# One ring of three PSUM banks for pass-1 scores, transposed maxima, queries and values

## The chip, the cores and the metric

The kernel runs on one core of a Trainium2 chip. The core has five engines, each of which executes its own instruction stream in order and meets the others at semaphores: TensorE (PE; its weight loads, PEld, are listed apart from its matmuls), VectorE (DVE), ScalarE (ACT), GpSimd (POOL) and SyncE (SP, which here only issues DMAs). PE writes its results to PSUM, which has eight banks of 512 float32 values per partition; DVE and ACT read them there. The metric is the device time of one execution in microseconds.

## The reference

The input is 16 graphs of 512 nodes with 128 features. A graph attention layer comes first, with a residual; then a feed-forward block with attention, also with a residual. All is float32. The part that this change touches is the attention of the second block, for each of 16 batches and 4 heads, with 4 experts a head and a head width of 32:

```
q = jnp.einsum('bnsd,neod->bneso', sx, wq)
k = jnp.einsum('bnsd,nod->bnso', sx, wk)
v = jnp.einsum('bnsd,nod->bnso', sx, wv)
scores = jnp.einsum('bnesd,bntd->bnest', q, k) * d ** 0.5 + causal
att = jax.nn.softmax(scores, axis=-1)
qkv = jnp.einsum('bnest,bntd->bnesd', att, v)
```

Then follow a gate over the experts, a layer norm with a residual, two small linear layers, a second layer norm and a gate over the heads.

## The kernel before, in words

The graph layer runs first, batch by batch. The feed-forward phase then runs as one software pipeline: an outer loop over batches (two more than there are, to drain it), an inner one over the four head steps n, and within a step eleven units u. Every engine walks through the same loop and does its own part of each unit; the order in which it does so is written out by hand in its block, and the engines are joined by semaphores alone.

A head takes three steps. In step one, PE computes the scores once to find the row maxima (pass 1: `scores_pass1`, matmuls at L1239 and, for the shorter tiles, a causal mask at L1244). The eleven units are eight tiles of one expert (widths 512 and 384), two units of two experts and one of four. DVE reduces each unit to row maxima (`reduce`, L947 for single experts, L952 for the rest) and then negates them (L959, L961). In steps two and three the head's scores are computed again, transposed and with the maxima subtracted (pass 2: `scores_pass2`, L1260), ACT takes the exponentials (L1216) and writes the causal seed into the next bank (L1199), and PE multiplies by the values (L1280) and sums (L1293). So while PE computes pass 1 of one head, it computes pass 2 of one or two earlier heads: after each pass-1 unit it issues a pass-2 unit and then what `between` lists for this place.

`between` holds, on PE, among others: at u=1 the transposition of the negated maxima of the previous head (L1308), which ACT copies to SBUF (L1150) and a DMA brings into the queries' tile; at u=3 the queries of the head after the next (L1320), which ACT copies to q1 (L1154) and from which DVE subtracts q1 at its u=4 to get the low part q2 (L1068); at u=8 of n=1 the values of the next batch (L1327), which ACT copies (L1161). At u=7 of n=0, PE transposes fx (L1227), the scaled result of an earlier batch, which DVE computes at its u=6 (L1040).

PSUM's eight banks in this phase are two for pass 1 (`b_p1`), two for pass 2 (`b_p2`), and one each for the values' products (`b_out`), the sums (`b_sum`), the small preparations (`b_prep`: maxima, queries and values, in turn) and the tail (`b_tail`). A pass-1 unit uses bank `(h.n + u) % 2` and waits until the reduction of the unit two before it is done:

```
wait(pe, S["p1_reduced"], h.g * UNITS + u - 1)
```

The users of `b_prep` wait for each other's readers: the maxima for q2 or for the copy of the values, the queries for the copy of the maxima, the values for q2. In the trace `b_p1` and `b_p2` both show as `b_p`.

Of the kernel before, what the change touches and what calls it, by code (L numbers as in the profile page):

```python
# [4 lines left out]
F32 = mybir.dt.float32  # L5
# [3 lines left out]
ALU = mybir.AluOpType  # L9
ACT = mybir.ActivationFunctionType  # L10
AX = mybir.AxisListType

P = 128
B, N, F = 16, 512, 128
T = N // P
NH, NE, D = 4, 4, 32
# [3 lines left out]
UNITS = 11  # L20
UNITS2 = 10
ADDS = T - 1
SUMS = T - 1
LAG = 6
HEADS = B * NH
KROWS = 3 * D
SROWS = KROWS + 2
# [3 lines left out]
def wait(eng, sem, value):  # L31

    if isinstance(value, int) and value <= 0:
        return
    eng.wait_ge(sem, value)
# [37 lines left out]
def batch(i):  # L73
    return Batch(i, i % 2, i // 2)
# [639 lines left out]
def phase_ffn(nc, t, k, sig, stack):  # L714
# [9 lines left out]
    def psum(name, shape):  # L724
        return stack.enter_context(nc.psum_tensor(name, shape, F32))
# [10 lines left out]
    sxT = k["sxT_all"]  # L736
# [39 lines left out]
    fgw = sb("fgw", [P, T * NH])  # L776
    res = fo

    b_p1 = psum("b_p1", [P, 2, N])
    b_p2 = psum("b_p2", [P, 2, N])  # L780
    b_out = psum("b_out", [P, N])
    b_sum = psum("b_sum", [P, N])
    b_prep = psum("b_prep", [P, N])
    b_tail = psum("b_tail", [P, N])

    S = {n: sem("f_" + n) for n in (
# [12 lines left out]
    def heads(bt, n):  # L799

        return Head(bt, n), Head(bt, n - 1), Head(bt, n - 2), Head(bt, n + 1), Head(bt, n + 2)
# [9 lines left out]
        return prob_0[:, h.n % 2, v] if v < T else prob_j[:, v - T]  # L811

    FIRST, LAST = 0, B + 2

    with nc.Block() as block:
        @block.sync
# [118 lines left out]
        def _(dve):  # L935

            def reduce(h, u):

                tile, es = unit_pass1(u)
                width = (tile + 1) * P  # L940
                dve.wait_ge(S["p1"], h.g * UNITS + u + 1)
                if u == 0:
                    wait(dve, S["minus_max"], h.g - 1)
                src = b_p1[:, (h.n + u) % 2, 0:len(es) * width]
                if len(es) == 1:

                    nc.vector.tensor_tensor_reduce(out=src, in0=src, in1=k["causal"][:, N - width:N], scale=1.0,  # L947
                                                   scalar=-3e38, op0=ALU.add, op1=ALU.max,
                                                   accum_out=row_max[:, h.n % 2, es[0], tile:tile + 1]).then_inc(S["p1_reduced"], 1)
                    return  # L950
                src = src.rearrange("p (e c) -> p e c", e=len(es))
                nc.vector.tensor_reduce(row_max[:, h.n % 2, es[0]:es[0] + len(es), tile], src, AX.X,  # L952
                                        ALU.max).then_inc(S["p1_reduced"], 1)
# [107 lines left out]
            def between(bt, n, u):  # L1061
# [3 lines left out]
                mixed_h = mixed[:].rearrange("p t (n d) -> p (t n) d", n=NH)  # L1065
                if u == 4 and ahead.real():
                    dve.wait_ge(S["q1"], ahead.g + 1)
                    nc.vector.tensor_tensor(q2[:], b_prep[:], q1[:].bitcast(F32), ALU.subtract).then_inc(S["q2"], 1)  # L1068
                if u == (7, 8, 9, 8)[n] and ending.real():
                    dve.wait_ge(S["values"], (ending.g + 1) * T)  # L1070
                    dve.wait_ge(live_in, (ending.bt.num + 1) * 16 * NE)
# [71 lines left out]
        def _(act):  # L1143
            def between(bt, n, u):
                prev, ahead = Head(bt, n - 1), Head(bt, n + 2)
                t1, t2, nx = bt.shift(-1), bt.shift(-2), bt.shift(1)
                if u == 1 and prev.real():
                    act.wait_ge(S["mT"], prev.g + 1)
                    wait(act, qm_in[(prev.n - 1) % NH], (prev.bt.num + (prev.n - 1) // NH + 1) * 16)
                    nc.scalar.activation(mrow[:], b_prep[0:2 * T * NE, 0:P], ACT.Copy).then_inc(S["mrow"], 1)  # L1150
                if u == 3 and ahead.real():
                    act.wait_ge(S["q"], ahead.g + 1)
                    wait(act, qs_in[(ahead.n - 1) % NH], (ahead.bt.num + (ahead.n - 1) // NH + 1) * 48)
                    nc.scalar.activation(q1[:], b_prep[:], ACT.Copy).then_inc(S["q1"], 1)  # L1154
                if n == 0 and u == 2 and nx.real():
                    wait(act, ks_in[(nx.par + 1) % 2], (nx.half + nx.par) * 48)
                    nc.scalar.activation(s1[:], sxT[:, nx.num], ACT.Copy).then_inc(S["s1"], 1)
                if n == 1 and u == 8 and nx.real():
                    act.wait_ge(S["v"], nx.num + 1)
                    wait(act, S["values"], (nx.num - 1) * NH * T)  # L1160
                    nc.scalar.activation(V[:, nx.par].rearrange("p t f -> p (t f)"), b_prep[:], ACT.Copy).then_inc(S["V"], 1)  # L1161
                if n == 2 and t1.real():
                    if u == 1:
                        act.wait_ge(S["gate_mm"], t1.num + 1)
                        nc.scalar.activation(SG[:], b_sum[:], ACT.Copy).then_inc(S["SG"], 1)
                    if u == 9:
                        act.wait_ge(S["w_chain"], (t1.num + 1) * 5)
                        nc.scalar.activation(gexp[:], logit[:], ACT.Exp).then_inc(S["gexp"], 1)
                if n == 0 and t2.real():
                    if u == 1:  # L1170
                        act.wait_ge(S["yc_a"], t2.num + 1)
                        nc.scalar.activation(sq_a, fx[:], ACT.Square).then_inc(S["sq_a"], 1)
                    if u == 7:

                        act.wait_ge(S["fxT_mm"], t2.num + 1)
                        nc.scalar.activation(fxT[:], b_tail[:], ACT.Identity, scale=k["ln_g"][:], bias=k["ln_b"][:]).then_inc(S["fxT"], 1)
                if n == 0 and t2.real() and u == 9:
                    act.wait_ge(S["fc1"], t2.num + 1)
                    nc.scalar.activation(h1[:], b_tail[:], ACT.Relu, bias=k["b1"][:]).then_inc(S["relu"], 1)  # L1179
                if n == 1 and t2.real() and u == 8:  # L1180
                    act.wait_ge(S["yc_b"], t2.num + 1)
                    wait(act, stored, t2.num * 16)
                    nc.scalar.activation(fo[:], yc2, ACT.Square).then_inc(S["sq_b"], 1)
                if n == 2 and t2.real():
                    if u == 3:
                        act.wait_ge(S["foT_mm"], t2.num + 1)
                        nc.scalar.activation(foT[:], b_tail[:], ACT.Identity, scale=k["fn_gT"][:], bias=k["fn_bT"][:]).then_inc(S["foT"], 1)
                    if u == 5:
                        act.wait_ge(S["lg2"], t2.num + 1)
                        nc.scalar.activation(ex2[:], lg2[:], ACT.Exp).then_inc(S["ex2"], 1)  # L1190
# [33 lines left out]
        def _(pe):  # L1224
# [5 lines left out]
            def scores_pass1(h, u):  # L1230

                tile, es = unit_pass1(u)
                width = (tile + 1) * P
                bank = b_p1[:, (h.n + u) % 2, 0:len(es) * width].rearrange("p (e c) -> p e c", e=len(es))
                wait(pe, S["p1_reduced"], h.g * UNITS + u - 1)
                if u == 0:
                    pe.wait_ge(qs_in[h.n], (h.bt.num + 1) * 48)
                for i, e in enumerate(es):
# [59 lines left out]
            def between(bt, n, u):  # L1298
                _, begun, ending, nxt, ahead = heads(bt, n)
                t1, t2, nx = bt.shift(-1), bt.shift(-2), bt.shift(1)  # L1300
                if u == 1 and begun.real():

                    pe.wait_ge(S["minus_max"], begun.g + 1)
                    if n == 2 and nx.real():
                        pe.wait_ge(S["V"], nx.num + 1)
                    elif nxt.real():
                        pe.wait_ge(S["q2"], nxt.g + 1)
                    nc.tensor.transpose(b_prep[0:2 * T * NE, 0:P], minus_max[:].bitcast(F32).rearrange("p m e t -> p (m e t)"),  # L1308
                                        ident[:]).then_inc(S["mT"], 1)
                if u == 3 and ahead.real():  # L1310

                    if ahead.n == 0:
                        pe.wait_ge(ks_in[ahead.bt.par], (ahead.bt.half + 1) * 48)
                    if begun.real():
                        pe.wait_ge(S["mrow"], begun.g + 1)
                    elif n == 2:
                        pe.wait_ge(S["V"], nx.num + 1)
                    elif nxt.real():
                        pe.wait_ge(S["q2"], nxt.g + 1)
                    nc.tensor.matmul(b_prep[:], k["wqk"][:, ahead.n], KS[0:KROWS, ahead.bt.par, ahead.n], start=True,  # L1320
                                     stop=True).then_inc(S["q"], 1)
                if n == 1 and nx.real():
                    if u == 8:
                        if ahead.real():
                            pe.wait_ge(S["q2"], ahead.g + 1)
                        for i in range(T):
                            ins = nc.tensor.matmul(b_prep[:, P * i:P * i + P], sxT[:, nx.num, P * i:P * i + P], k["wv"][:],  # L1327
                                                   start=True, stop=True)
                        ins.then_inc(S["v"], 1)
                if ending.real():  # L1330
# [113 lines left out]
```

## Time and profile before

| what | value |
|---|---|
| median of three runs | 1246.3 us (1241.85 to 1251.68) |
| profiled execution, its own time | 1242.66 us |
| its span, first to last instruction | 1240.9 us |
| mean granted TensorE clock | 0.949 of 2.4 GHz |
| chain of waits that ended last, by engine | PE 59%, DVE 20%, ACT 7%, issue 6%, POOL 5%, DMA 2% |
| pass-1 matmuls at L1239 | 1024, 332 us busy in two groups |
| pass-1 reductions, L947 and L952 | 704, 448 us busy in two groups |

The span is 1.8 us shorter than the time of the same execution. The busy share of an engine is a mean over the whole span; the graph layer takes about the first 228 us. Matmuls are pipelined, and the end of one is modelled, so that PE can look busy while nothing new enters it.

### The profile page before, as it was taken

What the parts mean: (1) busy time and instruction counts of PE and PEld (TensorE: products, weight loads), DVE (VectorE), ACT (ScalarE), POOL (GpSimd) and SP (SyncE); (2) the same over time, 40 slices, a digit from 0 to 9 for tenths busy, and PEclk for the clock granted to TensorE, in tenths of its full rate; (3) what the DMA queues carried; (4) which work ended last, traced back from release to release, by engine and by line L of the source; (5) the groups of instructions that cost most, each with busy time, mean ns of one, the idle gap of its engine ahead of it and who ended that gap; (6) DMA issues with size and microseconds to landing.
All of it is one profiled execution on the core that took longest, in us unless ns stands there. A gap on an engine that the chain in (4) does not pass through costs nothing.

```text
span 1240.9 us, 21938 instructions
## 1 busy us (share of the span) xinstructions
PE 1071.9 (86%) x7335; PEld 586.4 (47%) x7335; DVE 967.9 (78%) x2573; ACT 793.6 (64%) x1504; POOL 692.1 (56%) x615
## 2 busy tenths in 40 slices
PE   5787888699899999899999999999999899999843
PEld 3554454354445545454544454545455445544421
DVE  5997996566878787888888888888888888798542
ACT  5786886167576667666666766676667676666610
POOL 4676774023546555555565655556465656555653
PEclk9998999599999999998999999999999999999965
DMA  6322340676464747474736364656565564743000
GB/s 194 120 93 87 127 111 1 99 99 90 60 94 62 106 64 101 66 97 61 96 62 95 62 96 76 90 81 89 80 88 81 77 95 62 108 68 51 11 9 8
DMA packets 74528, 99.72 MB, mean 80 GB/s; under 512 B 8240, under 2 KB 35280, under 8 KB 74416
## 3 DMA queue, kind: packets, MB, share of 16 engines
q1 hardware_dynamic: 74416, 98.32, 48.9%
q8 instruction: 59, 0.97, 0.4%
q14 instruction: 53, 0.43, 0.1%
HBM read 21.36 MB, written 4.19 MB: 21 GB/s over the span
## 4 chain that ended last, share of the span: by engine, by line
PE 59%; DVE 20%; ACT 7%; issue 6%; POOL 5%; DMA 2%; SPq 0%; POOLq 0%; ACTq 0%; DVEq 0%
PE b_out L1280 12%; PE b_p L1239 12%; PE b_p L1260 8%; PE b_sum L1293 7%; DVE b_p L947 4%; ACT s_prob_j L1216 4%; PE b_tail L1227 3%; PE b_tail L1381 3%; PE b_hp L613 3%; PE b_p L1244 2%; POOL rstd L310 2%; DVE s_row_max L952 2%; DVE e L368 2%; DVE fo L1105 2%; ACT b_p L1199 1%
## 5 line engine op out<-in xcount | busy, mean ns | idle before, releaser
L947 DVE CUSTOM_DVE_ANT_0 b_p<-b_p,causal 128x512 f32<-128x512 f32 (+1 forms) x512 | 316.3, 634 | 80.1 <-PE b_p L1239 78.3
L899 POOL TENSOR_TENSOR s_prob<-s_prob,s_prob_j 128x512 f32<-128x512 f32 x192 | 254.4, 1348 | 206.4 <-DVE minus_max L961 134.7
L1216 ACT ACTIVATE s_prob_j<-b_p 128x512 f32<-128x512 f32 x384 | 226.3, 589 | 116.3 <-PE b_p L1260 115.7
L1216 ACT ACTIVATE s_prob<-b_p 128x512 f32<-128x512 f32 x256 | 152.7, 597 | 152.8 <-PE b_p L1260 150.0
L1239 PE MATMUL b_p<-KS,QS_low 96*128 96x256 f32 (+3 forms) x512 | 175.0, 400 | 9.5 <-DVE s_row_max L947 4.2
L952 DVE TENSOR_REDUCE s_row_max<-b_p 128x2 f32<-128x512 f32 (+1 forms) x192 | 131.7, 686 | 46.6 <-PE b_p L1244 46.1
L1260 PE MATMUL b_p<-QS_high,KS 98*128 98x512 f32 x320 | 146.1, 457 | 19.0 <-ACT b_p L1199 17.4
L1199 ACT ACTIVATE b_p<-causalT 128x512 f32<-128x512 bf16 x255 | 153.3, 601 | 8.2
L1239 PE MATMUL b_p<-KS,QS_high 96*128 96x256 f32 (+3 forms) x512 | 156.9, 363 | 1.2
L1239 PEld LDWEIGHTS b_p<-KS,QS_low 96*128 96x128 f32 x512 | 91.2, 198 | 124.7 <-issue 41.2
L1260 PE MATMUL b_p<-QS_low,KS 98*128 98x512 f32 x320 | 142.4, 445 | 7.5 <-ACT b_p L1199 5.2
L1239 PEld LDWEIGHTS b_p<-KS,QS_high 96*128 96x128 f32 x512 | 88.3, 190 | 85.6 <-DVE s_row_max L947 42.3
L1280 PE MATMUL b_out<-s_prob_j,V 128*32 128x384 f32 (+2 forms) x1536 | 115.7, 406 | 1.5 <-ACT s_prob_j L1216 1.5
L885 POOL TENSOR_TENSOR rstd_b<-var_b,neg_half 128x16 f32<-128x16 f32 x16 | 46.6, 2912 | 110.8 <-DVE var_b L1036 110.8
L1280 PE MATMUL b_out<-s_prob,V 128*32 128x512 f32 x512 | 68.8, 609 | 19.4 <-DVE OT L1072 19.4
L1260 PEld LDWEIGHTS b_p<-QS_high,KS 98*128 98x128 f32 x320 | 62.3, 195 | 48.5 <-ACT b_p L1199 37.6
L310 POOL TENSOR_TENSOR rstd<-var_eps,neg_half 128x8 f32<-128x8 f32 (+1 forms) x20 | 42.7, 2133 | 71.0 <-DVE var_eps L359 71.0
L916 POOL TENSOR_TENSOR h<-h,pmT 128x512 f32<-128x512 f32 x16 | 18.6, 1163 | 101.0 <-ACT h L1179 101.0
L947 DVE DVE_READ_ACCUMULATOR2_ANT s_row_max<- 128x1 f32 x512 | 72.0, 141 | 0.0
L1260 PEld LDWEIGHTS b_p<-QS_low,KS 98*128 98x128 f32 x320 | 62.9, 196 | 17.7 <-ACT b_p L1199 11.5
L613 PE MATMUL b_hp<-probT,hs 128*128 128x512 f32 x128 | 66.9, 634 | 3.3 <-DVE probT L380 3.3
L1280 PEld LDWEIGHTS b_out<-s_prob_j,V 128*32 128x32 f32 x1536 | 37.3, 111 | 67.6 <-issue 50.6
(171 smaller groups left out, 2080.3 us busy)
## 6 DMA issues: line engine op xcount, KB each, us to landing
QS_low<-q SPq DMA_DIRECT2D x96, 256.0 KB, 5.6
QS_high<-q SPq DMA_DIRECT2D x96, 256.0 KB, 6.7
adj<-in_adj SPq DMA_DIRECT2D x16, 1024.0 KB, 5.6
KS<-s SPq DMA_DIRECT2D x48, 256.0 KB, 5.6
live<-live SPq DMA_DIRECT2D x64, 128.0 KB, 9.0
x_all<-in_x SPq DMA_DIRECT2D x16, 256.0 KB, 5.8
out<-fo SPq DMA_DIRECT2D x16, 256.0 KB, 5.7
QS_low<-mrow SPq DMA_DIRECT2D x32, 16.0 KB
```

The source lines that it names most:

```text
L310: nc.gpsimd.tensor_tensor(both(rstd, a, c), both(var_eps, a, c), k["neg_half"][:, 0:T * (a + c)].rearrange("p (k t) -> p k t", t=T), ALU.p ...
L613: return nc.tensor.matmul(b_hp[:], hs[:, g.par, m, 0:F], probT[:, m], start=(m == 0), stop=(m == T - 1))
L885: nc.gpsimd.tensor_tensor(out[:], var[:], k["neg_half"][:], ALU.pow).then_inc(out_sem, 1)
L899: nc.gpsimd.tensor_tensor(to, to, prob_j[:, v - T], ALU.add).then_inc(S["added"], 1)
L947: nc.vector.tensor_tensor_reduce(out=src, in0=src, in1=k["causal"][:, N - width:N], scale=1.0, scalar=-3e38, op0=ALU.add, op1=ALU.max, acc ...
L952: nc.vector.tensor_reduce(row_max[:, h.n % 2, es[0]:es[0] + len(es), tile], src, AX.X, ALU.max).then_inc(S["p1_reduced"], 1)
L1199: nc.scalar.activation(b_p2[:, w % 2].rearrange("p (e q) -> p e q", e=NE), bcast(k["causalT"][:], 1, NE), ACT.Copy).then_inc(S["seeded"], 1)
L1216: nc.scalar.activation(prob(h, v).rearrange("p e q -> p (e q)"), b_p2[:, v % 2], ACT.Exp, scale=SCALE).then_inc(S["p2_exp"], 1)
L1239: ins = nc.tensor.matmul(bank[:, i], QS[h.n // 2][0:KROWS, h.n % 2, e, P * tile:P * tile + P], KS[0:KROWS, h.bt.par, h.n, 0:width], start= ...
L1260: ins = nc.tensor.matmul(bank, KS[:, h.bt.par, h.n, P * j:P * j + P], QS[h.n // 2][:, h.n % 2, :, P * i:P * i + P], start=not seeded, stop ...
L1280: ins = nc.tensor.matmul(b_out[D * e:D * e + D, P * j:N].rearrange("p (i q) -> p i q", q=P), V[:, h.bt.par, j, D * h.n:D * h.n + D], prob_ ...
L1293: ins = nc.tensor.matmul(b_sum[D * e:D * e + D, P * j:N].rearrange("p (i q) -> p i q", q=P), k["ones_n"][:, h.n], prob_of(h, j, e), start= ...
```

## The change

The banks of `b_p1` and `b_prep`, three together, become one tensor `b_ring`. A generator lists its users in PE's program order, and each takes the next bank of the three: so every user waits until the third user before it has been read. What the readers are stays the same: the reduction for a score unit, ACT's copy for maxima and values, DVE's subtraction (q2) for queries. In a head's step the order is s0 s1 max s2 s3 query s4 s5 s6 s7 s8 s9 s10, with a value after s8 at n=1.

```
+RING = 3
-    b_p1 = psum("b_p1", [P, 2, N])
+    b_ring = psum("b_ring", [P, RING, N])
-    b_prep = psum("b_prep", [P, N])
+    def ring_order():
+        for i in range(FIRST, LAST):
+            for n in range(NH):
+                bt = batch(i)
+                cur, begun, _, _, ahead = heads(bt, n)
+                for u in range(UNITS):
+                    if cur.real():
+                        yield "score", cur.g, u
+                    if u == 1 and begun.real():
+                        yield "max", begun.g, 0
+                    if u == 3 and ahead.real():
+                        yield "query", ahead.g, 0
+                    if n == 1 and u == 8 and bt.shift(1).real():
+                        yield "value", bt.num + 1, 0
+    order = list(ring_order())
+    place = {use: r for r, use in enumerate(order)}
+    def ring(kind, num, u=0):
+        return b_ring[:, place[kind, num, u] % RING]
+    def wait_ring(pe, kind, num, u=0):
+        r = place[kind, num, u] - RING
+        if r < 0:
+            return
+        kind, num, u = order[r]
+        if kind == "score":
+            pe.wait_ge(S["p1_reduced"], num * UNITS + u + 1)
+        if kind == "max":
+            pe.wait_ge(S["mrow"], num + 1)
+        if kind == "query":
+            pe.wait_ge(S["q2"], num + 1)
+        if kind == "value":
+            pe.wait_ge(S["V"], num + 1)
...
...
-                wait(pe, S["p1_reduced"], h.g * UNITS + u - 1)
+                wait_ring(pe, "score", h.g, u)
...
                     pe.wait_ge(S["minus_max"], begun.g + 1)
-                    if n == 2 and nx.real():
-                        pe.wait_ge(S["V"], nx.num + 1)
-                    elif nxt.real():
-                        pe.wait_ge(S["q2"], nxt.g + 1)
+                    wait_ring(pe, "max", begun.g)
...
-                    if begun.real():
-                        pe.wait_ge(S["mrow"], begun.g + 1)
-                    elif n == 2:
-                        pe.wait_ge(S["V"], nx.num + 1)
-                    elif nxt.real():
-                        pe.wait_ge(S["q2"], nxt.g + 1)
+                    wait_ring(pe, "query", ahead.g)
...
-                        if ahead.real():
-                            pe.wait_ge(S["q2"], ahead.g + 1)
+                        wait_ring(pe, "value", nx.num)
```

Elsewhere only the names of the banks change. No engine's instructions are moved; what changes is which bank an instruction names and what it waits for. PE's instructions at n=0, from the queries (u=3) to the values (u=6), in the kernel before, where `b_p` stands for pass-1 and pass-2 banks, `QS` and `KS` for queries and keys, and `f_p1_reduced` counts the reductions:

```order
L1320 MATMUL b_prep<-KS,wqk 128x512 [waits f_mrow]
L1239 MATMUL b_p<-KS,QS_low 128x384 [waits f_p1_reduced]
L1260 MATMUL b_p<-QS_high,KS 128x512 [waits f_seeded]
L1280 MATMUL b_out<-s_prob_j,V 32x384 [waits f_p2_exp]
L1280 MATMUL b_out<-s_prob_j,V 32x384 x3
L1280 MATMUL b_out<-s_prob_j,V 32x256 [waits f_p2_exp]
L1280 MATMUL b_out<-s_prob_j,V 32x256 x3
L1239 MATMUL b_p<-KS,QS_low 128x384 [waits f_p1_reduced] x2
L1260 MATMUL b_p<-QS_high,KS 128x512 [waits qm_in3,f_seeded]
L1280 MATMUL b_out<-s_prob_j,V 32x128 [waits f_p2_exp]
```

And the same place in the changed kernel:

```order
L1350 MATMUL b_ring<-KS,wqk 128x512 [waits f_mrow]
L1277 MATMUL b_ring<-KS,QS_low 128x384 [waits f_p1_reduced]
L1298 MATMUL b_p<-QS_high,KS 128x512 [waits f_seeded]
L1318 MATMUL b_out<-s_prob_j,V 32x384 [waits f_p2_exp]
L1318 MATMUL b_out<-s_prob_j,V 32x384 x3
L1318 MATMUL b_out<-s_prob_j,V 32x256 [waits f_p2_exp]
L1318 MATMUL b_out<-s_prob_j,V 32x256 x3
L1277 MATMUL b_ring<-KS,QS_low 128x384 [waits f_p1_reduced]
L1277 MATMUL b_ring<-KS,QS_low 128x384 [waits f_q2]
L1298 MATMUL b_p<-QS_high,KS 128x512 [waits qm_in3,f_seeded]
```

The rows stand in the same order. The second of the two pass-1 units that follow the values, s6, now waits for q2, where both waited for a reduction.

## Rows read from the trace of the kernel before

**Rows 1.** The page: busy us (share of the span) and instructions of each engine.
```profile
PE 1071.9 (86%) x7335; PEld 586.4 (47%) x7335; DVE 967.9 (78%) x2573; ACT 793.6 (64%) x1504; POOL 692.1 (56%) x615
```

**Rows 2.** Waits: engine, line, releaser: us in total, times, longest us.
```profile
PEld b_p L1239 <- DVE s_row_max L947: 83.3, 168, 2.4
```

**Rows 3.** Timeline of PE, n=0: start us, us, instruction [idle before <-releaser].
```profile
693.71 0.28 PE L1308 MATMUL b_prep<-ident,minus_max 128*32 128x128 f32 x1
694.10 0.50 PE L1239 MATMUL b_p<-KS,QS_low 96*128 96x512 f32 x1
```

**Rows 4.** Timeline of DVE, the last instruction of r0 at n=0.
```profile
693.90 0.14 DVE L947 DVE_READ_ACCUMULATOR2_ANT s_row_max<- 128x1 f32 x1
```

**Rows 5.** Timeline of PE, n=0, from s6 to the transposes of fx.
```profile
699.01 0.34 PE L1239 MATMUL b_p<-KS,QS_low 96*128 96x384 f32 x1
699.19 0.39 PE L1260 MATMUL b_p<-QS_high,KS 98*128 98x512 f32 x1
699.75 0.42 PE L1280 MATMUL b_out<-s_prob_j,V 128*32 128x128 f32 x8 [0.17 <-ACT s_prob_j L1216]
...
700.75 0.44 PE L1239 MATMUL b_p<-KS,QS_low 96*128 96x384 f32 x1
701.04 0.40 PE L1260 MATMUL b_p<-QS_high,KS 98*128 98x512 f32 x1
702.14 0.66 PE L1227 MATMUL b_tail<-ident,fx 128*128 128x128 f32 x4 [0.71 <-DVE fx L1040]
```

**Rows 6.** Timeline of DVE, n=0: q2, r6 (its first instruction), fx.
```profile
699.24 0.69 DVE L1068 TENSOR_TENSOR q<-b_prep,q 128x512 fp32r<-128x512 f32 x1 [0.41 <-ACT q L1154]
...
700.92 0.56 DVE L947 CUSTOM_DVE_ANT_0 b_p<-b_p,causal 128x384 f32<-128x384 f32 x1
...
701.40 0.69 DVE L1040 TENSOR_TENSOR fx<-fx,rstd_a 128x512 f32<-128x512 f32 x1
```

**Rows 7.** Timeline of PE, n=1: s6, pass 2, values.
```profile
714.13 0.42 PE L1239 MATMUL b_p<-KS,QS_low 96*128 96x384 f32 x1
714.39 0.39 PE L1260 MATMUL b_p<-QS_low,KS 98*128 98x512 f32 x1
714.71 0.43 PE L1280 MATMUL b_out<-s_prob_j,V 128*32 128x128 f32 x8
```

**Rows 8.** Timeline of DVE, n=1: q2.
```profile
713.46 0.69 DVE L1068 TENSOR_TENSOR q<-b_prep,q 128x512 fp32r<-128x512 f32 x1 [0.62 <-ACT q L1154]
```

**Rows 9.** Timeline of PE: s6 of n=2 and of n=3.
```profile
729.73 0.42 PE L1239 MATMUL b_p<-KS,QS_high 96*128 96x384 f32 x1
...
744.79 0.34 PE L1239 MATMUL b_p<-KS,QS_high 96*128 96x384 f32 x1
```

**Rows 10.** Timeline of DVE: q2 of n=2 and of n=3.
```profile
728.12 0.69 DVE L1068 TENSOR_TENSOR q<-b_prep,q 128x512 fp32r<-128x512 f32 x1 [0.53 <-ACT q L1154]
...
744.14 0.69 DVE L1068 TENSOR_TENSOR q<-b_prep,q 128x512 fp32r<-128x512 f32 x1 [0.18 <-ACT q L1154]
```

**Rows 11.** Timeline of PE: s6 of n=0 in batches 1 and 14.
```profile
284.45 0.34 PE L1239 MATMUL b_p<-KS,QS_low 96*128 96x384 f32 x1
...
1052.88 0.34 PE L1239 MATMUL b_p<-KS,QS_low 96*128 96x384 f32 x1
```

**Rows 12.** Timeline of DVE: q2 of n=0 in batches 1 and 14.
```profile
284.70 0.69 DVE L1068 TENSOR_TENSOR q<-b_prep,q 128x512 fp32r<-128x512 f32 x1 [1.89 <-ACT q L1154]
...
1053.11 0.69 DVE L1068 TENSOR_TENSOR q<-b_prep,q 128x512 fp32r<-128x512 f32 x1 [0.41 <-ACT q L1154]
```

**Rows 13.** Timeline of ACT, n=1: the copy of the values.
```profile
718.20 0.58 ACT L1161 ACTIVATE V<-b_prep 128x512 f32<-128x512 f32 x1
```

**Rows 14.** Timeline of PE: s0 of n=2.
```profile
721.47 0.50 PE L1239 MATMUL b_p<-KS,QS_high 96*128 96x512 f32 x1
```

**Rows 15.** Windows, one batch each: length, busy (instructions) by engine, PEclk, DMA share, GB/s.
```profile
692.66:751.53 58.87, 54.52 (x412) 29.20 (x408) 49.21 (x127) 39.81 (x74) 34.60 (x31) 1.00 0.58 83
751.53:810.89 59.36, 55.84 (x412) 29.80 (x408) 49.36 (x127) 39.82 (x74) 34.60 (x31) 0.97 0.57 82
```

More of the change, by code:

```diff
@@ L943, in reduce @@
                     wait(dve, S["minus_max"], h.g - 1)
-                src = b_p1[:, (h.n + u) % 2, 0:len(es) * width]
+                src = ring("score", h.g, u)[:, 0:len(es) * width]
                 if len(es) == 1:
@@ L1067, in between @@
                     dve.wait_ge(S["q1"], ahead.g + 1)
-                    nc.vector.tensor_tensor(q2[:], b_prep[:], q1[:].bitcast(F32), ALU.subtract).then_inc(S["q2"], 1)
+                    nc.vector.tensor_tensor(q2[:], ring("query", ahead.g), q1[:].bitcast(F32), ALU.subtract).then_inc(S["q2"], 1)
                 if u == (7, 8, 9, 8)[n] and ending.real():
@@ L1149, in between @@
                     wait(act, qm_in[(prev.n - 1) % NH], (prev.bt.num + (prev.n - 1) // NH + 1) * 16)
-                    nc.scalar.activation(mrow[:], b_prep[0:2 * T * NE, 0:P], ACT.Copy).then_inc(S["mrow"], 1)
+                    nc.scalar.activation(mrow[:], ring("max", prev.g)[0:2 * T * NE, 0:P], ACT.Copy).then_inc(S["mrow"], 1)
                 if u == 3 and ahead.real():
@@ L1153, in between @@
                     wait(act, qs_in[(ahead.n - 1) % NH], (ahead.bt.num + (ahead.n - 1) // NH + 1) * 48)
-                    nc.scalar.activation(q1[:], b_prep[:], ACT.Copy).then_inc(S["q1"], 1)
+                    nc.scalar.activation(q1[:], ring("query", ahead.g), ACT.Copy).then_inc(S["q1"], 1)
                 if n == 0 and u == 2 and nx.real():
@@ L1160, in between @@
                     wait(act, S["values"], (nx.num - 1) * NH * T)
-                    nc.scalar.activation(V[:, nx.par].rearrange("p t f -> p (t f)"), b_prep[:], ACT.Copy).then_inc(S["V"], 1)
+                    nc.scalar.activation(V[:, nx.par].rearrange("p t f -> p (t f)"), ring("value", nx.num), ACT.Copy).then_inc(S["V"], 1)
                 if n == 2 and t1.real():
@@ L1233, in scores_pass1 @@
                 width = (tile + 1) * P
-                bank = b_p1[:, (h.n + u) % 2, 0:len(es) * width].rearrange("p (e c) -> p e c", e=len(es))
-                wait(pe, S["p1_reduced"], h.g * UNITS + u - 1)
+                bank = ring("score", h.g, u)[:, 0:len(es) * width].rearrange("p (e c) -> p e c", e=len(es))
+                wait_ring(pe, "score", h.g, u)
                 if u == 0:
@@ L1303, in between @@
                     pe.wait_ge(S["minus_max"], begun.g + 1)
-                    if n == 2 and nx.real():
-                        pe.wait_ge(S["V"], nx.num + 1)
-                    elif nxt.real():
-                        pe.wait_ge(S["q2"], nxt.g + 1)
-                    nc.tensor.transpose(b_prep[0:2 * T * NE, 0:P], minus_max[:].bitcast(F32).rearrange("p m e t -> p (m e t)"),
+                    wait_ring(pe, "max", begun.g)
+                    nc.tensor.transpose(ring("max", begun.g)[0:2 * T * NE, 0:P], minus_max[:].bitcast(F32).rearrange("p m e t -> p (m e t)"),
                                         ident[:]).then_inc(S["mT"], 1)
@@ L1313, in between @@
                         pe.wait_ge(ks_in[ahead.bt.par], (ahead.bt.half + 1) * 48)
-                    if begun.real():
-                        pe.wait_ge(S["mrow"], begun.g + 1)
-                    elif n == 2:
-                        pe.wait_ge(S["V"], nx.num + 1)
-                    elif nxt.real():
-                        pe.wait_ge(S["q2"], nxt.g + 1)
-                    nc.tensor.matmul(b_prep[:], k["wqk"][:, ahead.n], KS[0:KROWS, ahead.bt.par, ahead.n], start=True,
+                    wait_ring(pe, "query", ahead.g)
+                    nc.tensor.matmul(ring("query", ahead.g), k["wqk"][:, ahead.n], KS[0:KROWS, ahead.bt.par, ahead.n], start=True,
                                      stop=True).then_inc(S["q"], 1)
@@ L1323, in between @@
                     if u == 8:
-                        if ahead.real():
-                            pe.wait_ge(S["q2"], ahead.g + 1)
+                        wait_ring(pe, "value", nx.num)
                         for i in range(T):
-                            ins = nc.tensor.matmul(b_prep[:, P * i:P * i + P], sxT[:, nx.num, P * i:P * i + P], k["wv"][:],
+                            ins = nc.tensor.matmul(ring("value", nx.num)[:, P * i:P * i + P], sxT[:, nx.num, P * i:P * i + P], k["wv"][:],
                                                    start=True, stop=True)
```

## The prediction

> **Names.** s0 to s10 are the eleven pass-1 score units of one head on PE (TensorE), r0 to r10 their reductions on DVE (VectorE); "max", "query" and "value" are the other users of the banks. n is the head's step in a batch, 0 to 3. q2 is the DVE subtraction at L1068, which is the last reader of a query bank. Batches count from 0; the rows are of batch 8 unless said otherwise.
>
> **What bounds the kernel now.** I began with the busy line [rows 1]: PE 86%, DVE 78%, ACT 64%. No engine is full, so what counts is which wait of an in-order engine ends last. The table of waits came next [rows 2]: it puts 83.3 us of idle weight-load time down to pass-1 reductions, over 168 waits, and that line is what a third bank seems made for. A weight load can stand while an earlier matmul still streams, however, so I went to the timelines of PE and DVE to see where the matmul itself is held. There, s2 of n=0 starts at 694.10 [rows 3], 0.06 us after r0 ended at 693.90 + 0.14 = 694.04 [rows 4]: it was held, by (at most) 0.39 us after the transpose at 693.71. I then counted all pass-1 units of batches 1 to 14 in the same way: of 616, 83 start within 0.1 us of the end of the reduction that they wait for. Of these, 82 are s2, s3 or s4, of which the one in [rows 3, 4] is typical; one is s8. Units s5 to s10, s0 and s1 wait for PE's own work, the other engines' results for it, or nothing.
>
> **The change, part by part.** PE's program order and the number of banks stay; only banks and waits differ. In the new ring each user waits for the third user before it. With the order s0 s1 max s2 s3 query s4 ... this gives:
>
> - s2 to s5 still wait for r0 to r3, two units back, because max or query stands in between. So the 82 holds stay as they are: gain 0.
> - s7 to s10, s0 and s1 wait one unit further back than before. They were not held, save one in 616: gain 0, at most that one hold. A matmul that is earlier nowhere triggers nothing on DVE or ACT.
> - Max now waits for r10 instead of q2 or the value copy. It waits for the negated maxima anyway, which come after r10: 0.
> - Query waits for the copy of the maxima, as before: 0.
> - Value (n=1) waits for r6 instead of q2. It is issued behind s8, which had to wait for r6 before: 0.
> - s0 of n=2 takes over the wait for the value copy, which max had two units later. The copy ends at 718.20 + 0.58 = 718.78 [rows 13]; s0 starts at 721.47 [rows 14], 2.7 us later: 0. If that cover went, PE would stand with all of n=2 behind it.
> - **s6 waits for q2 instead of r4.** On DVE q2 comes after r4 and waits for ACT's copy of the queries too. This is the one wait that can cost, and behind it on PE stand the pass-2 unit, the values, the sums and s7; ACT's exponentials and r6 wait for those.
>
> The price of the last point, by n. At n=0, q2 ends at 699.24 + 0.69 = 699.93 [rows 6]. With the 0.06 us above, s6 starts at 699.99, not 699.01 [rows 5]: 0.98 us late. Pass 2 follows 0.26 us behind and the values 0.32 us behind that (distances of n=1, where none waits: 714.13, 714.39, 714.71 [rows 7]), so pass 2 starts at 700.25, not 699.19, and the values at 700.57, not 699.75: 0.82 us late, since they had waited for ACT there and now don't. From values to s7 it takes 1.00 us and to the next pass 2 another 0.29 us [rows 5]: 701.86. The transposes of fx could then start 0.32 us later, at 702.18. They started at 702.14, because they waited for fx, which ends at 701.40 + 0.69 = 702.09 [rows 6]. Is fx itself on time? It stands behind r6, which began at 700.92 [rows 6]; s6 would end at 699.99 + 0.42 = 700.41 (the length of the same unit at n=1 [rows 7]), so yes. **So 0.98 us of wait leave 0.04 us.** The cover is PE's wait for fx.
>
> This holds for 10 batches: the first and the last have s6 at 284.45 and 1052.88 and q2 end at 285.39 and 1053.80 [rows 11, 12]. In five others s6 came after q2, and cost nothing; in batches 0 and 15 the pipeline fills or drains.
>
> At n=1, q2 ends at 714.15 [rows 8], s6 would go from 714.13 to 714.21: 0.08 us. At n=3, q2 ends at 744.83 [rows 10], s6 goes from 744.79 to 744.89: 0.10 us. I know of no cover here and count all of it. At n=2, q2 ends at 728.81 [rows 10] and s6 starts at 729.73 [rows 9]: 0.
>
> Sum: 10 x 0.04 + 15 x 0.08 + 15 x 0.10 = 3.1 us. The profiled execution took 1242.66 us, so it would take 1245.8; against the median of the three runs, 1246.3, it is 1249.4. The other end for the s6 wait is that nothing covers it: 10 x 0.98 + 2.7 = 12.5 us. I take 3.1, as the cover is there in the rows. The end below is 0: the delay of n=1 and n=3 may vanish in a later hold.
>
> A price the trace shows only aside is that of TensorE's clock. The batch from 692.66 ran at a granted 1.00 and took 58.87 us; the next, at 0.97, with one stretch at 1.2 GHz, took 59.36 [rows 15]: 0.49 us for one fall. The new idle time at s6 stands shortly after the holds at s2 to s4; if each of the ten batches got a fall, it would be 4.9 us. I count none, and keep it for the range. The Trainium skill ("TensorE: Matmul & The Clock Gate", "A second HAM failure mode: psum-queue depth-cycling") tells of a kernel that cycled through PSUM banks, idled briefly between groups, and saw its clock swing between two levels. By that these falls would come; the trace has such falls, but none that can be laid to s6.
>
> **The rivals.**
>
> A. *The ring frees the holds.* For it speaks the size of [rows 2] and one hold of up to 0.39 us a head [rows 3]: over 60 heads 23 us, giving 1246.3 - 23 = 1223. Against it: the held units keep exactly the reduction they wait for. It decides if s2 to s4 no longer start 0.06 us behind r0 to r2. The Trainium skill ("Perfetto Trace Analysis", "Matmuls") says that independent matmul groups should rotate through different PSUM banks, so that the evacuation of one runs beside the matmuls of the next; by that rule this change gains. The trace agrees that evacuation holds PE [rows 3, 4].
>
> B. *Slower: the wait on q2 isn't covered.* Place: s6 at n=0. If fx slips with s6, all of 0.98 us reaches the end of the batch. The point from which it decides is the end of s6 passing the start of r6, 700.92: q2 has to end about 0.5 us later than in these rows, for instance because ACT's copy of the queries, which q2 waits for, slips. Price 12.5 us, with the ten clock falls 17.4 us: 1246.3 + 17.4 = 1263.7.
>
> C. *Nothing at all*: later holds at s2 to s4 swallow the 0.08 and 0.10 us as well, since there PE waits for DVE anyway. 1246.3. Against: much of what DVE does between is itself paced by PE.
>
> **How the numbers follow.** Chances: forecast 0.58, C 0.23, A 0.08, B 0.11. The predicted time is the forecast's, 1249.4 us. About 1% (12.5 us: below 1233.8 or above 1258.8) is what a measurement of this kernel tells from no change, as its three runs spread over 0.8%. A is outside the lower bound, B outside the upper; forecast and C are within: faster 0.08, same 0.81, slower 0.11. Range: forecast and C, widened below by the spread of the runs (about 5 us) and above to the uncovered 12.5 us over the median, 1258.8, rounded up: 1241 to 1260.
>
> **What would show it.** In the profile after: s6 of n=0 starts about 0.06 us behind q2's end, with a wait on q2 as a new line of PE or its weight loads (about 10 x 1 us), and the wait of the fx transposes shrinks from about 0.7 us to near nothing; s6 of n=1 and n=3 start just behind q2; s2 to s4 are held as before; the batch period stays within 0.3 us of 58.9. The prediction is wrong if s2 to s4 come free, if r6 and fx are late at n=0, or if the clock falls in most batches.

## The result, and the profile after

The changed kernel takes 1273.12 us (median; 1269.14 to 1276.52) against 1244.13 us of the kernel before in the same comparison: a ratio of 1.0228, with a 95% interval of 1.0193 to 1.0262. It is slower by 2.3% (1.9 to 2.6%), some 29 us. The forecast of 1249.4 us missed, and the time lies above its range, 1241 to 1260. Slower by more than the noise is what rival B had said.

The page of the changed kernel (busy time by engine, and the clock that PE was granted in 40 slices of the span, in tenths):

```profile
span 1270.1 us, 21940 instructions
...
PE 1097.1 (86%) x7335; PEld 598.5 (47%) x7335; DVE 974.5 (77%) x2573; ACT 793.1 (62%) x1504; POOL 691.3 (54%) x615
...
PEclk9998998699998999999989898989899999989965
```

Against [rows 1], PE is busy 25 us longer with the same 7335 matmuls, and DVE 6.6 us. ACT and POOL are within 0.8 us of what they were. From the middle of the span on, every second slice or so has a lower clock. The table of waits has the new line that was forecast, and one that had been 4.2 us over 6 times before:

```profile
PE b_ring L1277 <- DVE s_row_max L985: 14.6, 15, 1.0
...
PEld b_ring L1277 <- DVE q L1106: 11.8, 23, 3.0
```

So about once a batch (15 times) PE stands for up to 1.0 us for a pass-1 reduction. The windows of two batches (columns as in [rows 15]; each starts at its s0 of n=0) show what this costs, with and without a fall of the clock, and the third row is the stretch at 1.2 GHz within the second batch:

```profile
579.51:639.65 60.14, 54.90 (x412) 29.33 (x409) 49.72 (x127) 39.87 (x74) 34.56 (x31) 1.00 0.57 81
...
701.46:763.08 61.62, 57.26 (x412) 30.38 (x408) 49.81 (x127) 39.80 (x74) 34.55 (x31) 0.94 0.56 79
...
706.01:712.84 6.83, 6.24 (x45) 2.68 (x44) 4.68 (x13) 4.04 (x8) 3.10 (x2) 0.50 0.30 53
```

A batch took 58.87 us before with the clock up [rows 15]. Now it takes 60.14 us where the clock stays up (one batch), and 61.3 to 61.8 us in each of the last eight full ones, all with such a stretch. The place is the beginning of n=0. PE there:

```profile
704.37 0.40 PE L1350 MATMUL b_ring<-KS,wqk 96*128 96x512 f32 x1
705.79 0.52 PE L1277 MATMUL b_ring<-KS,QS_low 96*128 96x384 f32 x1 [1.02 <-DVE s_row_max L985]
706.90 0.79 PE L1298 MATMUL b_p<-QS_high,KS 98*128 98x512 f32 x1 [0.59 <-ACT b_p L1237]
```

s4 stands 1.02 us for r2, and the clock falls at 706.01. Why r2 is late is seen on DVE; the rows are the second step of the negation, r0's first instruction, the centring of an earlier batch's layer norm, and the last instruction of r2:

```profile
701.75 0.17 DVE L999 SCALAR_TENSOR_TENSOR minus_max<-s_row_max,minus_max 128x16 fp32r<-128x16 f32 x1
702.00 0.70 DVE L985 CUSTOM_DVE_ANT_0 b_ring<-b_ring,causal 128x512 f32<-128x512 f32 x1
...
703.26 1.81 DVE L1067 SCALAR_TENSOR_TENSOR fx<-sum_a,mixed 128x512 f32<-128x512 f32 x1
...
705.60 0.14 DVE L985 DVE_READ_ACCUMULATOR2_ANT s_row_max<- 128x1 f32 x1
```

The first three of these rows in the kernel before:

```profile
693.16 0.17 DVE L961 SCALAR_TENSOR_TENSOR minus_max<-s_row_max,minus_max 128x16 fp32r<-128x16 f32 x1
693.28 0.70 DVE L947 CUSTOM_DVE_ANT_0 b_p<-b_p,causal 128x512 f32<-128x512 f32 x1
...
694.55 0.70 DVE L1029 SCALAR_TENSOR_TENSOR fx<-sum_a,mixed 128x512 f32<-128x512 f32 x1
```

The centring has the same operands and took 0.70 us before and 1.81 us after: 1.11 us more, in front of r2. What lies beside it is GpSimd's second of three adds (L899 before, L937 after). First the add in the kernel before, then in the changed one:

```profile
694.65 1.74 POOL L899 TENSOR_TENSOR s_prob<-s_prob,s_prob_j 128x512 f32<-128x512 f32 x1
```

```profile
703.24 1.27 POOL L937 TENSOR_TENSOR s_prob<-s_prob,s_prob_j 128x512 f32<-128x512 f32 x1
```

Before, the centring began 0.10 us ahead of the add, and it was the add that took longer (1.74 instead of 1.27 us). After, the add began 0.02 us ahead, and the centring took longer. Whichever begins second pays, and on DVE that delays r2, s4 and with them PE. The Trainium skill ("SBUF — State Buffer", "Who interferes with whom") says that a DVE instruction with two SBUF inputs contends with a GpSimd instruction that reads SBUF, that the ports they share are an exclusive lock, and that the order of issue decides who blocks. Both traces agree with it: the second one lost 1.11 us on DVE and 0.47 us on GpSimd.

The adds start 0.08 us after the negation ends, in both kernels (693.42 and 702.00). The centring follows r0 and r1. r0 started 0.12 us after the negation's start before, and 0.25 us after it now, since it now waits for s0: s0 begins 0.50 us ahead of the negation before (0.49 to 0.50 us in 13 of the batches 2 to 15) and 0.27 to 0.30 us ahead after (again in 13).

### The profile page after: what moved, and what is told of

It is laid out like the page before. It is cut to its first block, busy times and chain, and to the rows that moved or that the text cites. A ratio compares the mean times of both kernels' runs of the same rounds, so it can differ in the third digit from the quotient of the medians.

```text
span 1270.1 us, 21940 instructions
## 1 busy us (share of the span) xinstructions
PE 1097.1 (86%) x7335; PEld 598.5 (47%) x7335; DVE 974.5 (77%) x2573; ACT 793.1 (62%) x1504; POOL 691.3 (54%) x615
## 4 chain that ended last, share of the span: by engine, by line
PE 60%; DVE 20%; ACT 6%; issue 5%; POOL 5%; DMA 2%; SPq 1%; POOLq 0%; ACTq 0%; DVEq 0%
PE b_out L1318 13%; PE b_ring L1277 13%; PE b_p L1298 8%; PE b_sum L1331 7%; DVE b_ring L985 5%; PE b_tail L1410 3%; PE b_tail L1265 3%; ACT s_prob_j L1254 3%; PE b_hp L614 2%; PE b_ring L1282 2%; DVE fx L1067 2%; DVE fo L1143 2%; DVE s_row_max L990 2%; DVE e L369 2%; POOL rstd L311 1%
## 5 line engine op out<-in xcount | busy, mean ns | idle before, releaser
L985 DVE CUSTOM_DVE_ANT_0 b_ring<-b_ring,causal 128x512 f32<-128x512 f32 (+1 forms) x512 | 317.2, 634 | 95.1 <-PE b_ring L1277 92.4
L937 POOL TENSOR_TENSOR s_prob<-s_prob,s_prob_j 128x512 f32<-128x512 f32 x192 | 254.3, 1348 | 204.0 <-DVE minus_max L999 139.7
L1277 PE MATMUL b_ring<-KS,QS_low 96*128 96x256 f32 (+3 forms) x512 | 180.1, 411 | 23.6 <-DVE s_row_max L985 14.6
L1298 PE MATMUL b_p<-QS_high,KS 98*128 98x512 f32 x320 | 150.5, 471 | 18.2 <-ACT b_p L1237 18.2
L990 DVE TENSOR_REDUCE s_row_max<-b_ring 128x2 f32<-128x512 f32 (+1 forms) x192 | 131.8, 687 | 44.3 <-PE b_ring L1282 44.1
L1277 PE MATMUL b_ring<-KS,QS_high 96*128 96x256 f32 (+3 forms) x512 | 160.1, 366 | 2.2 <-DVE q L1106 0.9
L1277 PEld LDWEIGHTS b_ring<-KS,QS_low 96*128 96x128 f32 x512 | 93.6, 203 | 144.2 <-issue 50.8
L1277 PEld LDWEIGHTS b_ring<-KS,QS_high 96*128 96x128 f32 x512 | 89.3, 189 | 89.9 <-issue 45.1
L1318 PE MATMUL b_out<-s_prob_j,V 128*32 128x384 f32 (+2 forms) x1536 | 124.8, 432 | 0.0
L1318 PE MATMUL b_out<-s_prob,V 128*32 128x512 f32 x512 | 68.2, 604 | 19.4 <-DVE OT L1110 19.4
L1106 DVE TENSOR_TENSOR q<-b_ring,q 128x512 fp32r<-128x512 f32 x62 | 42.9, 692 | 41.8 <-ACT q L1192 41.8
```

Of the source, the lines that this page charges most:

```text
L937: nc.gpsimd.tensor_tensor(to, to, prob_j[:, v - T], ALU.add).then_inc(S["added"], 1)
L1277: ins = nc.tensor.matmul(bank[:, i], QS[h.n // 2][0:KROWS, h.n % 2, e, P * tile:P * tile + P], KS[0:KROWS, h.bt.par, h.n, 0:width], start= ...
L1298: ins = nc.tensor.matmul(bank, KS[:, h.bt.par, h.n, P * j:P * j + P], QS[h.n // 2][:, h.n % 2, :, P * i:P * i + P], start=not seeded, stop ...
L1318: ins = nc.tensor.matmul(b_out[D * e:D * e + D, P * j:N].rearrange("p (i q) -> p i q", q=P), V[:, h.bt.par, j, D * h.n:D * h.n + D], prob_ ...
```

## The experiments

Theories: **P**, the collision of the centring with the add, set off by a small delay of PE; **W**, the wait of s6 on q2 costs the time itself; **R**, something else in the ring.

**e1: a pause of DVE, with the old banks.**

```
                     if u == 1:
+                        nc.vector.tensor_reduce(pause[:, t2.num], <neg_half, 128x16>, AX.X, ALU.add)
                         centre(mixed_h, sum_a, fx[:], S["ln_a"], S["yc_a"], t2)
```

> The kernel before, banks and waits untouched, with one small DVE reduction of 128x16 (a like one took 0.17 us) ahead of the centring at n=0, whose result nobody uses. Theory P (collision): in the changed kernel the centring starts 1.34 us after the maxima were negated and takes 1.81 us, since GpSimd's second add has begun; before it starts 1.21 us after and takes 0.70 us. Then this pause alone makes the centring take about 1.8 us, s4 of n=0 is held about 1 us longer, and the time is 1262 to 1276 us. Theory W (the wait of s6 on q2 costs the time itself): no such wait here, so 15 x 0.17 = 2.6 us at most, 1243 to 1249 us.

Measured: 1247.87 us, ratio 1.0027 (1.0009 to 1.0045). P's number did not come, and W's did. The trace says why: the pause moved the centring by 0.08 us only, and it still began 0.02 us ahead of the add (at 694.96), so it did not come second, and this run does not yet decide between P and W:

```profile
694.94 0.68 DVE L1030 SCALAR_TENSOR_TENSOR fx<-sum_a,mixed 128x512 f32<-128x512 f32 x1
```

**e2: the wait alone, with the old banks.** In the pass-1 scores on PE:

```
                 wait(pe, S["p1_reduced"], h.g * UNITS + u - 1)
+                ahead = Head(h.bt, h.n + 2)
+                if u == 6 and ahead.real():
+                    pe.wait_ge(S["q2"], ahead.g + 1)
```

> The kernel before with its old banks; s6 additionally waits for q2, as in the ring, and nothing else of the ring is there. P and W both: the wait is the whole change, directly or by what it shifts, so 1266 to 1278 us. Theory R (another wait of the ring, s0 on the value copy or the maxima on r10, or the bank placement): 1243 to 1250 us.

Measured: 1275.71 us, ratio 1.0250 (1.0234 to 1.0265). The wait alone, with the old banks, brings the whole loss; R falls. The centring takes 1.75 us in the median, as in a collision. Its row (duration minimum/median/maximum in ns, first and last start):

```profile
L1029 DVE SCALAR_TENSOR_TENSOR fx<-sum_a,mixed x16: 685/1746/1754, 339.5 to 1241.1; 128x512 f32<-128x512 f32 x16
```

**e3: the ring, without the collision.** On GpSimd, in the changed kernel:

```
+                            if n == 0 and u == 1 and t2.real():
+                                pool.wait_ge(S["yc_a"], t2.num + 1)
                             add(ending, T + u)
```

> The changed kernel; at n=0 GpSimd's second add waits for the centring, so that the two cannot meet. P: the centring takes about 0.7 us again, s4 of n=0 is held as before, and the time falls back to 1244 to 1253 us. W: s6 still waits for q2, 1269 to 1278 us.

Measured: 1244.09 us, ratio 1.0005 (0.9989 to 1.0021). The loss is gone, though s6 still waits for q2, and PE's matmuls stand longer for it than in the changed kernel (6.3 us over 9 times there):

```profile
PE b_ring L1279 <- DVE q L1108: 11.8, 15, 2.6
```

W falls: 11.8 us of PE standing for q2 cost nothing at the end.

**e4, e5, e6: the wait at one n each.** As e2, with `h.n == 3`, `h.n == 0` or `h.n == 1` in the condition.

> The kernel before; s6 waits for q2 at n=3 alone, where the wait is some 0.10 us a head. P: the 0.10 us at the end of a batch makes r0 of n=0 start behind the negation, the centring then meets the add and takes 1.8 us: 1262 to 1276 us. W: 15 x 0.10 = 1.5 us, 1243 to 1249 us.

> The kernel before; s6 waits for q2 at n=0 alone, the place with the longest wait (0.98 us). P: the wait ends under the transposes' wait for fx, little of it is left at the end of the batch, the centring still begins before GpSimd's second add: 1243 to 1249 us. W: 1254 to 1275 us.

> The kernel before; s6 waits for q2 at n=1 alone (0.08 us). P: the delay ends in the holds of s3 and s4 at n=2 and doesn't reach the centring: 1243 to 1248 us. Another possibility under P is that it does reach it, then 1262 to 1276 us. W: 1243 to 1247 us.

Measured: n=3 alone 1274.79 us, 1.0245 (1.0225 to 1.0265); n=0 alone 1243.85 us, 0.9998 (0.9977 to 1.0019); n=1 alone 1244.88 us, 1.0004 (0.9984 to 1.0024). In these runs, as in e2, a held s6 starts 0.15 us behind q2's end (0.05 to 0.06 in the changed kernel): it is 0.19 us late at n=3, 0.17 at n=1 and 1.07 at n=0. So a short wait makes the whole loss at n=3 and none at n=1, and the longest makes none: the place counts, and not the length. DVE and then GpSimd in the kernel with the wait at n=3:

```profile
641.62 0.18 DVE L961 SCALAR_TENSOR_TENSOR minus_max<-s_row_max,minus_max 128x16 fp32r<-128x16 f32 x1
641.93 0.70 DVE L947 CUSTOM_DVE_ANT_0 b_p<-b_p,causal 128x512 f32<-128x512 f32 x1
...
643.19 1.75 DVE L1029 SCALAR_TENSOR_TENSOR fx<-sum_a,mixed 128x512 f32<-128x512 f32 x1
```

```profile
643.12 1.27 POOL L899 TENSOR_TENSOR s_prob<-s_prob,s_prob_j 128x512 f32<-128x512 f32 x1
```

s0 began at 641.39, 0.23 us ahead of the negation. In e5 and e6 it is 0.49 us ahead, as before. PE in e5, from s6 on, shows the wait at n=0 being swallowed:

```profile
702.63 0.41 PE L1242 MATMUL b_p<-KS,QS_low 96*128 96x384 f32 x1 [0.91 <-DVE q L1068]
702.88 0.39 PE L1263 MATMUL b_p<-QS_high,KS 98*128 98x512 f32 x1
703.20 0.42 PE L1283 MATMUL b_out<-s_prob_j,V 128*32 128x128 f32 x8
...
704.48 0.40 PE L1263 MATMUL b_p<-QS_high,KS 98*128 98x512 f32 x1
704.72 0.52 PE L1227 MATMUL b_tail<-ident,fx 128*128 128x128 f32 x3
```

The transposes of fx follow the pass-2 unit at once, where they stood 0.71 us for fx before [rows 5]. They start 2.24 us after the end of q2 (2.21 in the kernel before), and s0 of n=1 starts 7.9 us after it in both: nothing of the wait is left there.

**e8: two pauses, with the old banks.** As e1, with the reduction issued twice.

> The kernel before, with two of the small reductions ahead of the centring where e1 had one. One moved it by 0.08 us, to 1.29 us after the negation, 0.02 us ahead of the second add, and it still took 0.68 us. Two should move it to about 1.37 us after, past the add's start at 1.31. P: the centring takes about 1.7 us, 1262 to 1276 us, with no wait on q2 anywhere. W, or any theory by which the collision is only a companion: another 3 us, 1246 to 1252 us.

Measured: 1273.93 us, ratio 1.0242 (1.0203 to 1.0280). The centring now begins 0.05 us behind the add:

```profile
703.38 1.78 DVE L1030 SCALAR_TENSOR_TENSOR fx<-sum_a,mixed 128x512 f32<-128x512 f32 x1
```

Between e1 and e8 the centring moved by 0.07 us against the add, and the time by 26 us. No wait and no bank differ from the kernel before: P holds.

**e10 and e13: the clock's part.** PE gets work whose result nobody reads, behind the queries at n=0, in the changed kernel (e10) and in the one before (e13). The wait ahead of it is for the last reader of the tail bank that it overwrites:

```
+                if n == 0 and u == 3 and t2.real():
+                    pe.wait_ge(S["on_used"], (t2.num + 1) * T)
+                    for _ in range(4):
+                        nc.tensor.matmul(b_tail[:], k["ident_bf"][:], k["causal"][:], start=True, stop=True)
```

> The changed kernel; at n=0, behind the queries and ahead of s4, PE multiplies four times 128x512 in bfloat16 into the free tail bank, work that nobody reads, in the 1.02 us in which it stands for r2. The centring still meets the add. Theory K (much of the loss is the clock that falls after this idle time): the stretches at 1.2 GHz become rarer, and a batch takes 60.1 to 60.6 us, as the one batch of the changed kernel without a fall (60.14), not 61.4: 1255 to 1266 us. Theory H (the hold of s4 is the loss, the clock only goes with it): 1270 us or more, since the work adds up to 0.4 us a batch where it doesn't fit.

> Control: the same four multiplications in the kernel before, where s4 of n=0 is held only 0.2 us. They cost at most 0.7 us a batch: 1244 to 1256 us. If they also shift the centring onto the add: about 1265 us.

Measured: e10 1253.74 us, 1.0079 (1.0061 to 1.0096); e13 1237.35 us, 0.9944 (0.9924 to 0.9964), faster than both kernels. Neither expectation of e13 foresaw that. One batch of e10, then one of e13:

```profile
694.68:754.70 60.02, 55.53 (x416) 29.55 (x413) 49.78 (x127) 39.77 (x74) 34.58 (x31) 1.00 0.57 81
```

```profile
687.42:746.09 58.67, 54.88 (x416) 29.52 (x413) 49.24 (x127) 39.70 (x74) 34.59 (x31) 1.00 0.59 83
```

In e10 the centring still collides in all batches but the two last (1.74 to 1.81 us), yet the clock does not fall once between 250 and 1160 us. In e13 it falls twice there, against six times in the kernel before. So these two, with nearly full clock, differ by the collision, as the ring without it costs nothing (e3): 1253.74 - 1237.35 = 16.4 us. That is 1.26 us for each of the 13 batches that collide in e10 and not in e13, of which the centring itself lost 1.11. The rest goes with the clock: 1273.12 - 1253.74 = 19.4 us in the changed kernel and 1244.13 - 1237.35 = 6.8 us in the kernel before. That collision (16.4) and clock (12.6) add up to 29 us is arithmetic and proves nothing by itself, and the terms carry the scatter of two comparisons. The traces give nearly the same split: from s0 of batch 2 to s0 of batch 15 the changed kernel took 796.9 us, e10 780.9, e13 766.9 and the kernel before 770.6, which makes 14.1 us for the collision, and 16.0 and 3.7 us for the falls.

**e9, e11, e12: can more be had by keeping the adds apart?** The second add waits for the centring and the third for the variance, in the kernel before (e9, e12) and in the changed one (e11). To e3's edit this adds:

```
+                            if n == 0 and u == 2 and t2.real():
+                                pool.wait_ge(S["var_a"], t2.num + 1)
```

> The kernel before, with GpSimd's second add at n=0 behind the centring and the third behind the variance, which took 0.99 us beside that add and 0.17 us alone. P says only that neither DVE instruction is late any more; DVE then has 0.8 us more before r3 of n=0, but q2 waits for ACT there, so 1240 to 1247 us. If r3 sets the pace, 15 x 0.8 us less: 1232 us. If the later adds hold the sums: up to 1255 us.

> The changed kernel with the second add behind the centring and the third behind the variance at n=0. P: no collision, and the ring itself neither gains nor costs: 1239 to 1247 us, the same as the kernel before with these two waits. If a third bank gains once nothing collides: below 1236 us.

> The kernel before with those two waits once more, in more rounds, beside the ring with them. It took 1241.86 us, 0.16% under the kernel before and within the interval. Expected: 1239 to 1244 us, a ratio of 0.997 to 1.000.

Measured: e9 1241.86 us, 0.9984 (0.9966 to 1.0003); e12, the same, 1241.35 us, 0.9988 (0.9973 to 1.0003); e11 1244.28 us, 1.0002 (0.9989 to 1.0016). No gain that can be told from none, though in e9 DVE's scaling of the variance takes 0.17 us where it took 0.99 in the kernel before: a collision that delays DVE there costs nothing that these runs can measure. And the ring, with nothing colliding, is no better than the old banks: a third bank for pass 1 is worth nothing here.

## Why the prediction was wrong, step by step

- **The holds at s2 to s4 stay, gain 0: right.** In the trace after, 82 units of batches 1 to 14 start within 0.1 us of the reduction that they wait for, all at s2, s3 and s4. Rival A falls with it, and e3 and e11 confirm that the ring gains nothing.
- **Max, query, value and s0 of n=2 cost nothing: right.** The wait on q2 alone makes the whole difference (e2).
- **n=0: 0.98 us of wait leave 0.04: right.** e5 measured a ratio of 0.9998, and its transposes of fx start 0.03 us later, measured from q2. (Of batches 1 to 14, nine and not ten have s6 ahead of q2 in the kernel before, which changes the sum by 0.04 us. In the changed kernel itself s6 of n=0 comes 0.65 us after q2 from batch 7 on, as PE is late there already.) Rival B put the loss here, where fx would slip. Its sign came true; its place did not.
- **n=1, 0.08 us a batch, counted whole:** no cost can be told from none, as rival C had it; e6 measured 1.0004 (0.9984 to 1.0024).
- **n=3, "0.10 us", 15 times, 1.5 us: this term failed.** The wait at n=3 alone measured 1.0245, 30 us (e4). In the changed kernel s6 was 0.10 us late, as forecast, but the pass-2 unit behind it was 0.20 us late, and PE carried all of that to s0 of the next batch. The rows are pass 2 of n=3 and s0 in the kernel before, and then q2, pass 2 and s0 in the changed one:

```profile
744.96 0.39 PE L1260 MATMUL b_p<-QS_high,KS 98*128 98x512 f32 x1
751.53 0.50 PE L1239 MATMUL b_p<-KS,QS_low 96*128 96x512 f32 x1
```

```profile
693.86 0.69 DVE L1106 TENSOR_TENSOR q<-b_ring,q 128x512 fp32r<-128x512 f32 x1 [0.17 <-ACT q L1192]
694.88 0.39 PE L1298 MATMUL b_p<-QS_high,KS 98*128 98x512 f32 x1
701.46 0.50 PE L1277 MATMUL b_ring<-KS,QS_low 96*128 96x512 f32 x1
```

Pass 2 starts 0.82 us after q2's start before [rows 10] and 1.02 us after. From pass 2 to s0 it is 6.57 and 6.58 us. In e4, s6 is 0.19 us late, pass 2 and s0 are 0.27 us late. The negation on DVE does not move with PE (from pass 2 to it, 7.08 us before and 6.87 us after), so s0 stands some 0.2 to 0.27 us later against it. That turned r0 from waiting for DVE to waiting for PE, and moved the centring behind GpSimd's add. So the step that failed is that the late PE was priced at its own 0.10 us: the prediction followed what was queued behind s6 on PE, DVE and ACT, and has no row of GpSimd, whose add then cost DVE 1.11 us a batch and brought the falls of the clock with it. A row of the kernel before would have shown that the centring has a second length:

```profile
L1029 DVE SCALAR_TENSOR_TENSOR fx<-sum_a,mixed x16: 689/697/1760, 336.5 to 1206.9; 128x512 f32<-128x512 f32 x16
```

The same instruction took 0.70 us as a rule and 1.76 us once, in batch 2, which was the longest of all (60.87 us, with a fall of the clock). There s0 stood 0.24 us ahead of the negation instead of 0.50.

- **The clock, "0.49 us for one fall", none counted: mis-sized.** The falls did multiply, not because of s6 but with the 1.02 us that s4 stood: with work put into that gap they were gone (e10). Most lasted 6.83 us, where those in the batches of the kernel before lasted 3.41, and a batch with one took 61.62 us instead of 60.14, 1.5 us more. They cost about 12 us more than before (e10, e13), where 4.9 us had been kept for the range. The trace agrees with the Trainium skill ("TensorE: Matmul & The Clock Gate", "A second HAM failure mode: psum-queue depth-cycling") that brief idling between groups goes with a clock that swings; new banks were not needed for it, as e8 has the falls with the old ones.

What stays open: why pass 2 follows a held s6 of n=3 by 0.28 us (0.25 in e4) instead of 0.17. That makes about half of the 0.20 us in the changed kernel, and no run tried it by itself.

## What to carry to other kernels

When a change delays an engine by a tenth of a microsecond, ask not only who waits for it, but which two instructions of other engines start close together and exclude each other: list where DVE and GpSimd overlap, and look at the minimum, median and maximum of one instruction's duration, since a rare long one shows that such a pair is near. A wait that is covered (11.8 us here) can be harmless while a tiny uncovered one tips a race. Where such a race stands on a few hundredths, fix its order with a semaphore on the engine that has time to spare, as e3 does, before judging any other change.

## What the runs showed of the hardware

- A DVE instruction with two SBUF inputs took 0.70 us, or 1.73 to 1.82 us when a GpSimd add of 1.27 us had begun 0.01 to 0.10 us ahead of it; in the other order the add took 1.74 us, or 1.80 when the centring was only 0.02 us ahead (e1). A move of 0.07 us (e1 to e8) changed the kernel by 26 us.
- Once the clock fell in each batch, the batch took 61.3 to 61.8 us, and stretches at 1.2 GHz followed each other at 61.44 us (706.01, then 767.45).
- Four bfloat16 matmuls a batch that nobody reads, put behind the queries of n=0, took falls of the clock away between 250 and 1160 us, all in e10 and four of six in e13, and the kernel before became 0.56% faster (0.36 to 0.76%).
